# Loading the next weight block ahead of the current tiles' stores and masks, in whole blocks, and one shared semaphore for the second x load

### What is the reference?

```python
attn = jnp.einsum('ds,td->st', w1, w2) * sparse_mask      # 4096 x 4096
ffn(h)  = einsum('bsi,oi->bso', h, qweight*scales + scaled_zeros) + bias
gelu_mm(h) = gelu(einsum('bds,st->bdt', h, attn) + b2)
x = x + 0.5 * ffn(layernorm(x))
x = x + gelu_mm(layernorm(x))
x = x + 0.5 * ffn(layernorm(x))
```

### What was edited?

In stage one, GpSimd's program issues the w2T load of pair qq before the stores and quantized loads of pair qq-1, and the reload of `w1blk` behind them; SyncE's program issues the w2b load of pair qq before the masks of pair qq-1. Each load of `w2t` is one transfer of 4096 KB as it lands, where it was two of 2048 KB with a semaphore each, and the first tile of a pair waits for all of it. In stage two, the four x loads of the second half share one semaphore, and layer norm waits for all four.

```diff
+                    def emit_tiles(qq):
+                        tc_ = P_PAIRS[qq][1]
+                        for k in PAIR_TILES[qq]:
+                            Sg = K_TILES[k][3]
+                            g.wait_ge(p1_ev, k + 1)
+                            g.dma_start(
+                                out=amat[Sg * 128:(Sg + 1) * 128,
+                                         tc_ * 512:(tc_ + 1) * 512],
+                                in_=aev[:, (k % 2) * 512:(k % 2) * 512 + 512],
+                            ).then_inc(p1_st[k % 2], 16)
+                            for r in QW_AT.get(k, []):
+                                qw_load(r)
                     for qq, (sb, tc) in enumerate(P_PAIRS):
-                        if sb not in done_sb:
-                            done_sb.add(sb)
-                            if sb >= 1:
-                                g.wait_ge(p1_pe, K_BEFORE[SB_FIRST[sb]])
-                                for h in range(4):
-                                    g.dma_start(
...
                         if TC_FIRST[qq]:
                             if qq >= 2:
                                 g.wait_ge(p1_pe, K_BEFORE[qq - 1])
                                 if TC_FIRST[qq - 2]:
                                     g.wait_ge(wb_st[P_PAIRS[qq - 2][1]], 16)
...
                             g.dma_start(
-                                out=w2t[:, sl2:sl2 + 16 * 512]
+                                out=w2t[:, sl2:sl2 + NC * 512]
...
-                            ).then_inc(wtb_ld[qq % 2], 16)
-                        for k in PAIR_TILES[qq]:
...
+                        if qq >= 1:
+                            emit_tiles(qq - 1)
+                        if sb >= 1 and SB_FIRST[sb] == qq:
+                            g.wait_ge(p1_pe, K_BEFORE[qq])
+                            for h in range(4):
+                                g.dma_start(
...
+                    emit_tiles(NP - 1)
...
                 def _(sync):
+                    def emit_masks(qq):
+                        tc_ = P_PAIRS[qq][1]
                         for k in PAIR_TILES[qq]:
                             Sg = K_TILES[k][3]
+                            if k >= 2:
+                                sync.wait_ge(p1_ev, k - 1)
+                            sync.dma_start(
+                                out=mkt[:, (k % 2) * 512:(k % 2) * 512 + 512],
+                                in_=mask[Sg * 128:(Sg + 1) * 128,
+                                         tc_ * 512:(tc_ + 1) * 512],
+                            ).then_inc(mk_ld[k % 2], 16)
                     for qq, (sb, tc) in enumerate(P_PAIRS):
                         if not TC_FIRST[qq]:
                             sync.wait_ge(p1_pe, K_BEFORE[qq - 1])
...
                             sync.dma_start(
-                                out=w2t[:, sl2:sl2 + 16 * 512]
+                                out=w2t[:, sl2:sl2 + NC * 512]
...
+                        if qq >= 1:
+                            emit_masks(qq - 1)
+                    emit_masks(NP - 1)
...
-                                if k == PAIR_TILES[qq][0] and dc == 16:
-                                    if new_sb:
-                                        t.wait_ge(w1_ldb, 32 * (sb + 1))
-                                    t.wait_ge(
-                                        (wtb_ld if TC_FIRST[qq] else wrb_ld)
-                                        [qq % 2], WT_CNT[qq])
+                                if new_sb and k == PAIR_TILES[qq][0] and dc == 16:
+                                    t.wait_ge(w1_ldb, 32 * (sb + 1))
...
-                        ).then_inc(x_l2[j], 16)
+                        ).then_inc(x_ld2, 16)
...
-                                    if u == 0:
-                                        s.wait_ge(x_ld, 64)
-                                    else:
-                                        s.wait_ge(x_l2[j], 16)
+                                    s.wait_ge(x_ld if u == 0 else x_ld2, 64)
```

More of the change, by code:

```diff
@@ L167, in build_nc @@
     wr_ld = semn("wr_ld", 2)
-    wtb_ld = semn("wtb_ld", 2)
-    wrb_ld = semn("wrb_ld", 2)
     mk_ld = semn("mk_ld", 2)
@@ L172, in build_nc @@
     x_ld = sem1("x_ld")
-    x_l2 = semn("x_l2", 4)
+    x_ld2 = sem1("x_ld2")
     st_o = semn("st_o", 4)
@@ L228, in qw_load @@
                                     ).then_inc(q_ld[r % 2], 16)
-                    done_sb = set()
-                    for qq, (sb, tc) in enumerate(P_PAIRS):
-                        if sb not in done_sb:
-                            done_sb.add(sb)
-                            if sb >= 1:
-                                g.wait_ge(p1_pe, K_BEFORE[SB_FIRST[sb]])
-                                for h in range(4):
-                                    g.dma_start(
[L237 to L242, removed]
+                    def emit_tiles(qq):
[10 more added lines that the diff above has]
+                                qw_load(r)
+                    for qq, (sb, tc) in enumerate(P_PAIRS):
                         if TC_FIRST[qq]:
@@ L248, in _ @@
                             sl2 = (qq % 2) * NC * 512
-                            w2Tv = w2T.rearrange("(c p) t -> p c t", p=128)
                             g.dma_start(
-                                out=w2t[:, sl2:sl2 + 16 * 512]
+                                out=w2t[:, sl2:sl2 + NC * 512]
                                     .rearrange("p (c t) -> p c t", t=512),
-                                in_=w2Tv[:, 0:16, tc * 512:(tc + 1) * 512],
+                                in_=w2T.rearrange("(c p) t -> p c t", p=128)
+                                    [:, :, tc * 512:(tc + 1) * 512],
@@ L254, in _ @@
                             ).then_inc(wt_ld[qq % 2], 16)
[L255 to L258, removed]
-                            ).then_inc(wtb_ld[qq % 2], 16)
+                        if qq >= 1:
[4 more added lines that the diff above has]
+                                g.dma_start(
+                                    out=w1blk[:]
+                                        .rearrange("p (c s) -> p c s", s=1024)
+                                        [:, h * 8:(h + 1) * 8, 0:1024],
+                                    in_=w1v[:, h * 8:(h + 1) * 8,
+                                            sb * 1024:(sb + 1) * 1024],
+                                ).then_inc(w1_lda if h < 2 else w1_ldb, 16)
@@ L260, in _ @@
+                    emit_tiles(NP - 1)
+                @block.sync
+                def _(sync):
+                    def emit_masks(qq):
+                        tc_ = P_PAIRS[qq][1]
                         for k in PAIR_TILES[qq]:
                             Sg = K_TILES[k][3]
[L262 to L272, removed]
+                            if k >= 2:
[5 more added lines that the diff above has]
+                            ).then_inc(mk_ld[k % 2], 16)
@@ L279, in _ @@
                             sl2 = (qq % 2) * NC * 512
-                            w2bv = w2b.rearrange("(c p) t -> p c t", p=128)
                             sync.dma_start(
-                                out=w2t[:, sl2:sl2 + 16 * 512]
+                                out=w2t[:, sl2:sl2 + NC * 512]
                                     .rearrange("p (c t) -> p c t", t=512),
-                                in_=w2bv[:, 0:16, tc * 512:(tc + 1) * 512],
+                                in_=w2b.rearrange("(c p) t -> p c t", p=128)
+                                    [:, :, tc * 512:(tc + 1) * 512],
                             ).then_inc(wr_ld[qq % 2], 16)
[L286 to L290, removed]
-                        for k in PAIR_TILES[qq]:
[L292 to L299, removed]
+                        if qq >= 1:
+                            emit_masks(qq - 1)
+                    emit_masks(NP - 1)
                 @block.vector
@@ L359, in _ @@
                             s.wait_ge(wt_ld[qq % 2], WT_CNT[qq])
-                            s.wait_ge(wtb_ld[qq % 2], WT_CNT[qq])
                             s.dma_start(
```

### What does the profiler show before the change?

How to read it: one execution, slowest core, us unless ns; L and a number is a source line. 1 busy time by engine, 2 the same in 40 slices (tenths; PEclk the granted TensorE clock), 3 DMA queues, 4 the chain that set the end, 5 groups by cost and what they waited for, 6 DMA issues and landing times.

```text
span 3005.2 us, 25530 instructions; the slowest of 8 cores (2942.3 to 3005.2 us)
## 1 busy us (share of the span) xinstructions
PE 1895.6 (63%) x8280; PEld 846.3 (28%) x8280; DVE 754.9 (25%) x3395; ACT 168.4 (6%) x157; POOL 88.1 (3%) x132
## 2 busy tenths in 40 slices
PE   0652355820748226463999665889649986758996
PEld 0220122300324102231333322333223333223332
DVE  0032234520545114354000323200040014241000
ACT  0000000000000000004000213000040002130000
POOL 1000000010000000000000000000000000000000
PEclk9976677865778657775999766899859986768898
DMA  9799989999698996976333014134283330241432
GB/s 155 144 176 171 176 150 139 187 185 172 126 144 184 185 175 130 162 146 199 107 117 112 23 51 135 57 113 160 75 267 112 112 117 19 65 121 64 144 128 112
DMA packets 402927, 399.51 MB, mean 133 GB/s; under 512 B 135920, under 2 KB 371216, under 8 KB 396656
## 3 DMA queue, kind: packets, MB, share of 16 engines
q0 software_dynamic: 57984, 117.37, 24.9%
q1 hardware_dynamic: 180336, 213.39, 24.3%
q10 hardware_dynamic: 164480, 67.11, 10.4%
HBM read 407.47 MB, written 91.10 MB: 166 GB/s over the span
## 4 chain that ended last, share of the span: by engine, by line
PE 54%; DVE 13%; another core or an unknown queue 13%; DMA 11%; issue 5%; ACT 2%; DVEq 1%; POOL 0%; ACTq 0%; SPq 0%; POOLq 0%
PE ps L579 36%; PE pa L410 13%; DMA w2t<-w2T 9%; DVE asm L338 3%; DVE x_sb L661 3%; DVE wout L314 2%; DVE hT L647 2%; DVE h_tmp L636 2%; PE tr L559 2%; PE ptr L385 2%; DMA x_sb<-x_in 2%; PE ps L589 2%; ACT sq_scr L523 1%; ACT gel L541 1%
## 5 line engine op out<-in xcount | busy, mean ns | idle before, releaser
L579 PE MATMUL ps<-mv,hT 128*128 128x512 bf16 x4536 | 1092.5, 407 | 141.7 <-DVE x_sb L661 137.1
L410 PE MATMUL pa<-w2t,w1blk 128*128 128x512 bf16 x1760 | 473.1, 437 | 656.5 <-DMA w2t<-w2T 403.3
L579 PEld LDWEIGHTS ps<-mv,hT 128*128 128x128 bf16 x4536 | 465.9, 103 | 766.4 <-issue 303.4
L410 PEld LDWEIGHTS pa<-w2t,w1blk 128*128 128x128 bf16 x1760 | 189.0, 109 | 927.0 <-issue 779.8
L661 DVE SCALAR_TENSOR_TENSOR x_sb<-ps,x_sb 128x512 f32<-128x512 f32 x128 | 80.8, 687 | 1000.3 <-PE ps L589 1000.3
L559 PE MATMUL tr<-ident_bf,h_tmp 128*128 128x128 bf16 x768 | 132.1, 266 | 234.2 <-DVE h_tmp L636 221.6
L326 DVE TENSOR_TENSOR aev<-pa,mkt 128x512 bf16<-128x512 f32 x55 | 37.9, 688 | 810.2 <-PE pa L410 810.2
L314 DVE TENSOR_SCALAR wout<-qt,scl_sb,zro_sb 128x128 bf16<-128x128 bf16 x1024 | 233.7, 323 | 0.0
L385 PE MATMUL ptr<-ident_bf,wout 128*128 128x128 bf16 x1024 | 160.5, 229 | 53.8 <-DVE asm L338 43.5
L338 DVE COPY asm<-ptr 128x128 bf16<-128x128 bf16 x1024 | 166.4, 218 | 17.4 <-PE ptr L385 3.4
L559 PEld LDWEIGHTS tr<-ident_bf,h_tmp 128*128 128x128 bf16 x768 | 79.7, 104 | 288.0 <-issue 268.6
(11 more groups left out here) (33 smaller groups left out, 139.1 us busy)
## 6 DMA issues: line engine op xcount, KB each, us to landing
mv<-wdqT SPq DMA_DIRECT2D x32, 4096.0 KB, 15.1
w1blk<-w POOLq DMA_DIRECT2D x16, 2048.0 KB, 53.5
w2t<-w2T POOLq DMA_DIRECT2D x16, 2048.0 KB, 39.4
w2b<-w2t ACTq DMA_DIRECT2D x8, 4096.0 KB, 27.7
qt<-qw POOLq DMA_DIRECT2D x32, 1024.0 KB, 12.7
wdqT<-asm ACTq DMA_DIRECT2D x32, 1024.0 KB, 12.3
w2t<-w2b SPq DMA_DIRECT2D x12, 2048.0 KB, 52.9
y_out<-x_sb SPq DMA_DIRECT2D x8, 2048.0 KB, 17.3
```

Source lines behind the costliest of these rows:

```text
L410: ins = t.matmul(pa[k % 2][:], w1blk[:, dc * 1024 + st * 128: dc * 1024 + st * 128 + 128], w2t[:, (qq % 2) * NC * 512 + dc * 512: (qq % 2) ...
L579: t.matmul(psb[j][:], hT[:, ic * 512 + j * 128: ic * 512 + j * 128 + 128], mv[:, sl + ii * 512:sl + ii * 512 + 512], start=(ii == 0), stop ...
```

### How fast was the old version?

| what | value |
|---|---|
| runs of the kernel before | 3018.53 and 3141.01 us |
| profiled execution, its time | 3006.76 us |
| its span on the slowest core | 3005.2 us (cores 2942.3 to 3005.2) |
| TensorE matmul busy | 1895.6 us, 63% |
| VectorE busy | 754.9 us, 25% |
| chain that ended last | PE 54%, DVE 13%, another core or an unknown queue 13%, DMA 11% |
| stage one ends, x is asked for | about 1346 us |

### What was expected?

The prediction took nearly always busy DMA engines to bound stage one, so a hidden load needs spare DMA time. 94 us gained less 32 us at the restart took 62 us off 3007 us: 2945 us, range 2870 to 3040 us.

### What happened to the run time?

Run time went up by 1.6%.

The changed kernel takes 3063.26 us against 3006.18 us of the kernel before (medians of all runs). Ratios compare only executions in which both dies kept their usual clock; in the others one die ran at a lower granted clock and the time was some per cent longer. The ratio is 1.0155, with a 95% interval of 1.0128 to 1.0183: slower, where faster was forecast.

The account below looks back on a forecast made before the run.

Parts of the forecast that it names:

- 94 us gained in stage one: First 1346 us: early loads fill spare DMA time in five tile stretches, all of it taken as gain, 94 us.
- 32 us lost at the restart: Restart of the second token half: layer norm waits for the last x load, not the first; about 32 us added.
- several queues together also move more bytes: Stage one: queues together move 183 GB/s against 133 GB/s for one load alone, which may pay for new stalls.
- its way to the other side: Stage one: small transfers behind loads stall VectorE; stage one gains nothing or loses some 30 us; kernel 3040 to 3070 us.
- Giving up the halves: Stage one, w2t loads: waiting for the whole block costs little once the loads are early; no size given.

### Why was the prediction wrong?

The prediction was 94 us gained in stage one, less 32 us lost at the restart: 2945 us. The restart was right in its mechanism and some 5 to 10 us too dear. Of the 94 us about 11 were there, and those cannot be told from none.

**The restart: right, and the main cause of the slower time.** The prediction said that layer norm would wait for the last of four x loads instead of the first and that the four norms would not catch up, at a cost of 32 us. With the shared semaphore alone, in a kernel otherwise as before, the ratio was 1.0072 (1.0027 to 1.0117), and the time from the first y store to layer norm rose from 28.1 us to 54.4 us (medians of the cores). Taking the shared semaphore out of the changed kernel moved the ratio from 1.0056 to 0.9965, 27 us. So the shared semaphore costs 22 to 27 us, and it is the only part of the loss that came again: without it the changed kernel is level with the kernel before (0.9965, 0.9915 to 1.0015).

**The 94 us of spare DMA time: this step failed.** The prediction took all idle DMA time in the tile stretches as a gain, and argued that several queues together also move more bytes, which might pay for new stalls. Measured on one chip, stage one ended only 11 us earlier with the early loads (1317.2 to 1305.8 us), and on the last core 3 us. The idle time was filled, but not with more bytes: over the first 1180 us the DMA share of the median core rose from 0.90 to 0.95, and its rate went from 168 to 166.5 GB/s. The same bytes kept the engines busy for longer. The loads did leave TensorE's waits (403.3 to 102.3 us), but its waits for VectorE rose from 43.5 to 384.0 us in the profiled execution. Two things bear on that.

- The DMA engines were nearly full, so a load that starts earlier also delays what else is under way: a store to w2b, which the change does not touch, landed 43.7 us after its issue instead of 28.0 us (medians over the first 1220 us). When the dequantized weights were stored in 8 KB rows instead of 256 B pieces, which gave the engines room (a share of 0.84 instead of 0.93 over the first 1220 us), the same change brought stage one forward by 66.8 us (1289.4 to 1222.6 us), and the rate rose from 169 to 180 GB/s. How heavy the stores are decided most of what the early loads were worth. The Trainium skill says, in "DMA: Bandwidth & Descriptors", section "Issuing engines are not separate DMA queues", that transfers from all issuing engines share the same 16 DMA engines and interleave; the trace agrees: the loads were moved on the queues of GpSimd and SyncE, and the w2b stores that ScalarE issues took 43.7 instead of 28.0 us.
- The small transfers stand behind the 4 MB loads in their queues. VectorE waited 205.6 us for the result stores and 110.7 us for the masks, and for neither before. With 8 store tiles and 6 mask tiles, and the masks issued ahead of the loads, these 316 us of waits went, but stage one ended only 30 us earlier (1301.6 to 1271.8 us on one chip), while waits for w2b loads (250.0 us) and quantized weights (150.8 us) took their place. With the lighter stores the same step gave 43.9 us (1222.6 to 1178.7 us).

The prediction had named the second point as its way to the other side ("the small transfers behind the loads stall VectorE as long as the load used to stall TensorE"), with 3040 to 3070 us, and gave it too little weight. The measured 3063.26 us lies in that range partly by luck: the stalls came as described, but taking them away gave back only some 30 us. The slices of the kernel before, nine tenths DMA or more in 12 of the 18 of stage one, spoke against the 94 us. Idle time summed from windows is a ceiling on a gain, since it takes for granted that a load lands in exactly those gaps and slows nothing else.

**Giving up the halves: not settled.** The prediction said that waiting for a whole block instead of its first half costs little once the loads are early. At the start nothing is early: on the profiled cores the first tile reached VectorE at 112.1 us instead of 106.4 us, and the first matmul started at 101.1 us instead of 88.5 us (medians of the cores). No run put the halves back alone.

**What stays open.** In the first profile stage one of the changed kernel ended at 1336.5 us, 22 us later than before. The same stage one ended at 1301.6, 1302.5 and 1305.8 us in three later executions on two chips, and the ratio of the changed kernel was 1.0056 instead of 1.0155. About half of the first measured loss therefore belongs to a stage one that varies, and what it varies with was not found. It is not a single odd execution: the fastest of the 27 first runs took 3024.74 us, the fastest of the 12 later ones 2987.95 us. Nor was it tested whether small stores cost their time in the DMA engines themselves or in the memory behind them; a fixed ceiling at 168 GB/s is ruled out, since the same loads reached 180 GB/s beside larger packets.

### What carries over to other kernels?

Before moving a load ahead, read the DMA share of the stretch that it moves into and of the whole stage: where the share is near one, as here, a load that moves may only change whose wait it is; a share that rises while GB/s stays is no gain, and larger packets in another stream were worth 83 us. Look at what is issued behind the moved load on the same queue; small stores and masks there need more buffers, or their place ahead of it (30 to 44 us here). And a semaphore for each block of a load that is used block by block is worth its cost: here a shared one cost 22 to 27 us at one single restart.

### What did the runs show of the hardware?

Two things were not expected.

The packet size of a side stream moved the end of a whole stage, by 28 us with late loads and by 83 us with early ones. The queue of ScalarE's stores (q10), of the kernel before in its first 1300 us and then with rows of 8 KB in the first 1220 us (packets, MB, share of 16 engines):

```profile
q10 hardware_dynamic: 151109, 63.70, 22.7%
```

```profile
q10 hardware_dynamic: 32816, 58.72, 15.1%
```

That is 0.227 x 1300 = 295 us of all 16 engines for 63.7 MB against 0.151 x 1220 = 184 us for 58.7 MB, or 4.6 against 3.1 us for each MB. The Trainium skill says, in "DMA: Bandwidth & Descriptors", section "Why small descriptors are slow (HBM only)", that each packet carries a fixed overhead and each DMA operation a fixed amount of descriptor data; these rows agree in direction.

An issue can hold its engine. Issuing a mask on SyncE took 0.33 us as a rule and 47.4 us at most in the changed kernel (31.9 us before); the one of 37.6 us shown above stood right behind a w2b load. What such an issue waits for, no run shows. Tile mkt of the changed kernel (ns min/median/max):

```profile
L274 SPq DMA_DIRECT2D mkt<-mask x55: 327/328/47362, 1.1 to 1322.7; - x55
```
